# Hybrid attention and scan kernel: the drive of the scan by transposing a scaled input, the border's order, and the bias of q, k, v in the weights

**Profile.** One profiled execution on the slowest core, in us unless ns is written; L12 is line 12 of the kernel. 1 busy time (PEld: TensorE's weight loads), 2 busy tenths in 40 slices (PEclk: granted clock), 3 DMA queues, 4 the chain that ended last, 5 costly groups with the idle time before them and its releaser, 6 DMA issues. The chain is left out here.

```text
span 1467.7 us, 19284 instructions
## 1 busy us (share of the span) xinstructions
PE 1243.6 (85%) x6505; PEld 752.8 (51%) x6505; DVE 1057.6 (72%) x1671; ACT 856.1 (58%) x1781; POOL 409.5 (28%) x348
## 2 busy tenths in 40 slices
PE   3886889898999989898999989898899989876874
PEld 1343346553665446653656446554656446534643
DVE  0755558877886888967886878967886887855644
ACT  2542677567664767657573766657574766436531
POOL 2010005420354005420254005430254004422541
PEclk9986899999999999999999999999999999986995
DMA  2000001100110002100010001101010002101110
GB/s 69 1 8 0 1 30 59 36 1 30 29 56 17 31 1 58 44 1 30 23 57 23 18 13 58 44 1 30 22 51 22 30 1 58 37 0 44 51 29 7
DMA packets 31409, 41.24 MB, mean 28 GB/s; under 512 B 4617, under 2 KB 14674, under 8 KB 31314
## 3 DMA queue, kind: packets, MB, share of 16 engines
q1 hardware_dynamic: 31314, 40.02, 9.0%
HBM read 37.65 MB, written 2.36 MB: 27 GB/s over the span
## 5 line engine op out<-in xcount | busy, mean ns | idle before, releaser
L608 POOL TENSOR_TENSOR read<-state,c_row 128x1024 f32<-128x1024 f32 x128 | 301.6, 2363 | 338.3 <-DVE state L1118 85.1
L1118 DVE TENSOR_TENSOR_SCAN state<-decay,bank 128x512 f32<-128x512 f32 x256 | 298.7, 1205 | 88.1 <-PE bank L1426 81.9
L1426 PE MATMUL bank<-diagonal,dtu_t 128*128 128x128 f32 x2048 | 274.1, 288 | 55.4 <-DVE state L1118 51.4
L1426 PEld LDWEIGHTS bank<-diagonal,dtu_t 128*128 128x128 f32 x2048 | 256.9, 199 | 99.6 <-issue 85.8
L1442 PE MATMUL bank<-read,ident 128*128 128x512 f32 x512 | 244.4, 606 | 0.0
L690 ACT ACTIVATE decay<-dt,neg_a 128x510 f32<-128x510 f32 x256 | 169.5, 711 | 71.9 <-DVE state L1118 71.8
L701 ACT ACTIVATE diagonal<-ident,b_t 128x128 f32<-128x128 f32 x512 | 162.4, 390 | 29.1 <-PE bank L1426 29.1
L1366 PE MATMUL bank<-znt,omega 128*128 128x512 f32 x256 | 144.2, 646 | 29.4 <-ACT sqf L681 29.4
L1128 DVE TENSOR_TENSOR s_sb<-bank,causal 128x512 f32<-128x512 f32 x128 | 87.8, 686 | 80.0 <-PE bank L1379 80.0
L1442 PEld LDWEIGHTS bank<-read,ident 128*128 128x128 f32 x512 | 93.7, 198 | 80.4 <-issue 78.9
L678 ACT ACTIVATE expf<-bank,minus_s,root2s 128x512 f32<-128x512 f32 x128 | 99.4, 777 | 60.3 <-PE bank L1366 59.2
(11 more groups left out here) (234 smaller groups left out, 1770.7 us busy)
## 6 DMA issues: line engine op xcount, KB each, us to landing
c_row<-c_rows SPq DMA_DIRECT2D x128, 256.0 KB, 3.2
xa<-x_dram SPq DMA_DIRECT2D x8, 256.0 KB, 3.6
out_dram<-x SPq DMA_DIRECT2D x8, 256.0 KB, 2.4
omega<-omega_t_dram SPq DMA_DIRECT2D x1, 512.0 KB
c_rows<-xdbl SPq DMA_DIRECT2D x8, 32.0 KB, 1.6
wqkv<-w_qkv_t_dram SPq DMA_DIRECT2D x1, 192.0 KB
state<-w_down_dram SPq DMA_DIRECT2D x1, 176.0 KB, 2.7
state<-w_gate_dram SPq DMA_DIRECT2D x1, 128.0 KB, 2.0
```

The costliest lines, as they stand in the source:

```text
L608: pool.tensor_tensor(read[:, s % STATE_BUFFERS], state[:, s % STATE_BUFFERS], c_row[:, s % C_BUFFERS].unsqueeze(1).broadcast_to([P, DT, TO ...
L1118: dve.tensor_tensor_scan(state[:, s % STATE_BUFFERS, c], decay[:, s % 2, c].rearrange("p b t -> p (b t)"), bank[:, DRIVE_BANK + c], 0.0, A ...
L1426: last = pe.matmul(bank[:, DRIVE_BANK + c, t * P:(t + 1) * P], dtu_t[:, t, c * P:(c + 1) * P], diagonal[:, s % DIAGONALS, t], start=True, ...
```

**Old kernel.**

| what | before |
|---|---|
| time, median of 3 runs | 1472.12 us (1469.52 to 1475.14) |
| the profiled execution | 1469.62 us, span 1467.7 us |
| TensorE (PE) busy | 1243.6 us, 85%, 6505 instructions |
| VectorE (DVE) busy | 1057.6 us, 72% |
| ScalarE (ACT) busy | 856.1 us, 58% |
| GpSimd (POOL) busy | 409.5 us, 28% |
| mean granted clock of TensorE | 0.934 |

**Reference program.**

```python
x = x + attn_a(layernorm(x), ...)
x = x + ffn(layernorm(x), ...)
x = x + attn_b(layernorm(x), ...)
x = x + ffn(layernorm(x), ...)

# in attn_a
qkv = x @ w_qkv.T + b_qkv            # x is normed: its mean over channels is 0

# in attn_b, 256 inner channels, 16 states n
dt = softplus(dt @ dt_proj_w.T + dt_proj_b)
dA = exp(dt[..., None] * A)
dBu = (dt * u)[..., None] * Bm[:, :, None, :]     # the drive
h = dA_t * h + dBu_t                              # over time, for each state
y = einsum('lbdn,bln->bld', hs, Cm)
```

**Patch.** The drive is no longer `dtu_t` times a diagonal matrix. ScalarE multiplies `dtu_t` (tokens on the partitions, 256 channels wide) by the column of B, four activations of 128x256 instead of four of 128x128 for each state, and TensorE transposes the product into the same banks. The first two products of a group are made at slots 14 and 15 of the second half instead of 10 and 11, and the first drive is issued at slot 15 instead of 14. The bias of q, k, v is put into the weights once: the normed row is raised by one when it is copied out of PSUM, and the weights become W - (sum of W over channels)/128 + b/128, so the four bias matmuls of a turn go. At the border between the two halves `sum_states` is issued in another order, and ScalarE makes the features of the second pair ahead of the norm of the mixer.

```diff
-            def diagonal_in(gb, s):
+            def drive_by_token(gb, s):
 
                 act.wait_ge(b_t_done.sem, b_t_done.at(gb, 1))
-                act.wait_ge(drive_ps.sem, drive_ps.at(gb, max(s + 1 - DIAGONALS, 0) * DT))
+                act.wait_ge(dtu_t_done.sem, dtu_t_done.at(gb, DT))
+                act.wait_ge(drive_ps.sem, drive_ps.at(gb, max(s + 1 - DRIVES, 0) * DT))
                 for t in range(TILES):
-                    last = act.activation(diagonal[:, s % DIAGONALS, t], ident[:], ACT.Identity,
+                    last = act.activation(by_token[:, s % DRIVES, t], dtu_t[:, t], ACT.Identity,
                                           scale=b_t[:, t, s:s + 1])
-                last.then_inc(diagonal_done.sem, 1)
+                last.then_inc(by_token_done.sem, 1)
...
-                    act.activation(xnt_a[:], bank[:, 0], ACT.Copy).then_inc(xnt.sem, 1)
+                    act.activation(xnt_a[:], bank[:, 0], ACT.Identity, bias=1.0).then_inc(xnt.sem, 1)
...
-                if turn.has_mid and k in (10, 11):
-                    diagonal_in(mid, k - 10)
+                if turn.has_mid and k in (14, 15):
+                    drive_by_token(mid, k - 14)
...
                     features_in(turn.new, 0)
+                    features_in(turn.new, 1)
                 if turn.has_mid:
                     normalise(norm_b, turn.mid, x2, xn_b, layer=1)
-                if turn.has_new:
-                    features_in(turn.new, 1)
-                if turn.has_mid:
-
                     act.wait_ge(xnt_b_ps.sem, xnt_b_ps.at(turn.mid, 1))
...
+                if turn.is_first and k == 0:
+                    dve.wait_ge(bias_spread, 1)
+                    dve.tensor_tensor(wqkv[:], wqkv[:], bank[:, 7, 0:3 * C], ALU.add
+                                      ).then_inc(bias_folded, 1)
...
+            pe.matmul(bank[:, 7, 0:3 * C], minus_part[:], wqkv[:], start=True, stop=False)
+            pe.matmul(bank[:, 7, 0:3 * C], part[:], bqkv[:], start=False, stop=True
+                      ).then_inc(bias_spread, 1)
...
             def drive(gb, s):
 
-                pe.wait_ge(dtu_t_done.sem, dtu_t_done.at(gb, DT))
-                pe.wait_ge(diagonal_done.sem, diagonal_done.at(gb, s + 1))
+                pe.wait_ge(by_token_done.sem, by_token_done.at(gb, s + 1))
                 for c in range(DT):
                     scanned = half_done if c == 0 else state_done
                     pe.wait_ge(scanned.sem, scanned.at(gb, s))
                     for t in range(TILES):
-                        last = pe.matmul(bank[:, DRIVE_BANK + c, t * P:(t + 1) * P],
-                                         dtu_t[:, t, c * P:(c + 1) * P],
-                                         diagonal[:, s % DIAGONALS, t], start=True, stop=True)
+                        last = pe.transpose(bank[:, DRIVE_BANK + c, t * P:(t + 1) * P],
+                                            by_token[:, s % DRIVES, t, c * P:(c + 1) * P],
+                                            ident[:])
                     last.then_inc(drive_ps.sem, 1)
...
+                    if turn.is_first:
+                        pe.wait_ge(bias_folded, 1)
                     for t in range(TILES):
                         if QKV_BANKS[t] == 1:
                             pe.wait_ge(x1_done.sem, x1_done.at(mid, 1))
-                        pe.matmul(bank[:, QKV_BANKS[t], 0:3 * C], ones[:], bqkv[:], start=True,
-                                  stop=False)
                         pe.matmul(bank[:, QKV_BANKS[t], 0:3 * C], xnt_a[:, t * P:(t + 1) * P],
-                                  wqkv[:], start=False, stop=True).then_inc(qkv_ps.sem, 1)
+                                  wqkv[:], start=True, stop=True).then_inc(qkv_ps.sem, 1)
...
-                if turn.has_mid and k == 14:
+                if turn.has_mid and k == 15:
                     drive(mid, 0)
...
-                    if turn.has_old and k > 1:
-                        sum_states(old, k - 2)
+                    if turn.has_old:
+                        for s in SUMS[k]:
+                            sum_states(old, s)
                     attention_rest(turn, k)
-                if turn.has_old:
-                    sum_states(old, STATES - 2)
                 if turn.has_new:
                     project(new, 1)
                 if turn.has_old:
+                    sum_states(old, STATES - 2)
+                if turn.has_old and not turn.has_new:
                     sum_states(old, STATES - 1)
...
+                    if turn.has_old and turn.has_new and k == 0:
+                        sum_states(old, STATES - 1)
...
+SUMS = ((), ()) + tuple((s,) for s in range(11)) + ((11, 12), (), (13,))
```

More of the change, by code:

```diff
@@ L54 @@
 C_BUFFERS = 4
-DIAGONALS = 2
+DRIVES = 2
 DRIVE_BANK = 4
@@ L129, in build @@
         bqkv = sb("bqkv", [1, 3 * C])
-        ones = sb("ones", [1, P])
+        part = sb("part_of_channels", [1, P])
+        minus_part = sb("minus_part_of_channels", [P, P])
         wout = sb("wout", [P, C])
@@ L196, in build @@
         dtu_t = sb("dtu_t", [P, TILES, INNER])
-        diagonal = sb("diagonal", [P, DIAGONALS, TILES, P])
+        by_token = sb("drive_by_token", [P, DRIVES, TILES, INNER])
         dt_abs, dt_pos = half_x, tanh_x
@@ L225, in build @@
         scaled = sem("weights_scaled")
+        bias_spread = sem("qkv_bias_spread")
+        bias_folded = sem("qkv_bias_folded")
         class Norm:
@@ L370, in build @@
         dtu_t_done = events("b_dtu_t", DT)
-        diagonal_done = events("b_diagonal_of_b", STATES)
+        by_token_done = events("b_drive_by_token", STATES)
         dt_ps = events("b_dt_in_psum", DT)
@@ L506, in _ @@
             for tile, value in ((ident, 0.0), (causal, 1.0), (minus_half, -0.5),
-                                (plus_half, 0.5), (ones, 1.0)):
+                                (plus_half, 0.5), (part, 1.0 / C), (minus_part, -1.0 / C)):
                 pool.memset(tile[:], value).then_inc(built, 1)
@@ L892, in body @@
                     if turn.has_old and k + 2 < STATES:
-                        diagonal_in(turn.old, k + 2)
+                        drive_by_token(turn.old, k + 2)
                     attention_rest(turn, k)
@@ L1739 @@
 LOADS = 16
-BUILT = 8 + 2 + 3 + 2 + 1
+BUILT = 9 + 2 + 3 + 2 + 1
 DERIVED = 9
```

**After the run.** Run time went down by 3.8%.

| what | changed kernel | before |
|---|---|---|
| time, median | 1416.65 us of 5 runs (1410.00 to 1417.86) | 1471.48 us of 5 runs |
| ratio | 0.962, 95% interval 0.960 to 0.965 | |
| the profiled execution | 1410.0 us, span 1408.2 us | 1469.6 us, span 1467.7 us |
| TensorE busy, instructions | 1124.4 us, 5421 | 1243.6 us, 6505 |
| VectorE busy | 1065.5 us, 76% | 1057.6 us, 72% |

What follows compares the result with a forecast made beforehand. TensorE was taken to bound the drive half, with VectorE the largest load after the change. Drive-half and border gains less ScalarE's charge came to net 9 us over eight turns, 72 us: 1472 becomes 1400 us, range 1360 to 1438.

Steps and rivals of the forecast that it cites:

- the largest load: Drive half: TensorE falls from 74.4 to about 58 us, leaving VectorE's 64.7 us largest and capping the loss at 15.3 us.
- the gain of 8 us a turn in the stretch with the drives: Drive half: 8 us taken, somewhat less than the 11.7 us VectorE waited for drives there.
- 16.2 were forecast: TensorE's work in the drive half: 12.9 us less from 15 states' drives, about 3.3 us from the bias matmuls.
- not 9: Whole turn: net gain of 9 us, in each of eight turns with drives.
- The border: Between the halves of a turn: projecting and scoring ahead of the sums gives back about 2 us.
- The bias: Drive stretch: dropping the four bias matmuls takes about 3.3 us more off TensorE.
- 6 to 7 us more in the stretch: ScalarE's wider products in the drive stretch: 0.43 us more per state, reaching about 56 of 72 us, off the path.
- The 1 us a turn charged for the later first product: End of a turn: ScalarE's first products now come after the transposed input, charged 1 us a turn.
- The way to slower: Drive half: TensorE idles oftener, clock falls from 0.96 to about 0.65, 5 us more a turn, near 1510 us; slower 0.04.

**Why the prediction was right, and which terms were off.**

The forecast was 1400 us within 1360 to 1438; the kernel took 1416.65 us, 55 us less than before where 72 were forecast.

**The main cause.** In the kernel before, each of the eight 32-bit products of a drive is two matrix instructions; a transpose is one. A drive fell from 1.95 to 1.04 us, the drives of the kernel from 274.1 to 162.3 us. With the transposes alone turned back into multiplications by the identity, and ScalarE's product, the order and the bias left as changed, the kernel took 1459.0 us against 1416.65: 42 of the 55 us hang on the transposes, with half the matrix instructions. Of the 12 us that this kernel keeps, the trace shows 13 ahead of the turns with drives, where the bias matmuls are gone; six turns give 3 more, and 5 are lost behind them. The Trainium skill says in "Perfetto Trace Analysis", section "Transposes", that logical transposes should be issued as transposes, since "Transposes have special mux logic to skip arithmetic for transposes"; the trace agrees with the advice, 8 instructions and 1.04 us against 16 and 1.95 us for the same data. One instruction takes 295 ns as a transpose and 293 ns as a multiplication, so what the trace shows is their number; skipped arithmetic is not shown by any run here.

**The new limit.** The prediction said that VectorE would become the largest load of the half of a turn with the drives, and cap the gain. It is the largest load: busy 76.3 of 83.9 us there, TensorE 67.5. As a cap it explains only a part. With half of VectorE's scans left out its work in that half fell by 13.4 us, and the half by 2.8 us on average over six turns (84.8 to 82.0); the whole kernel took 1380.8 us, and in its profiled execution 14.6 of the 37.5 us gained lie in the last turns. With half of TensorE's summing left out the kernel took 1414.0 us, no less than the changed one: the drive half lost 1.0 us, and the other half of a turn, with the attention heads, grew by 2.1 us at a lower granted clock. What holds the drive half near 80 us is open.

**The term that was mis-sized** is the gain of 8 us a turn in the stretch with the drives. TensorE's work there fell nearly as worked out (82.4 to 67.5 us in one turn, 14.9 us where 16.2 were forecast), but the half shrank by 4.7 us on average over six turns (89.5 to 84.8), since VectorE's waits did not go as far as assumed. The prediction took 8 us as somewhat less than the 11.7 us that VectorE waited for drives in one stretch of 80 us. Over five turns it waited 9.4 us a turn, and 5.0 us a turn are left: 4.4 us went, close to the 4.7 us of the half. With the head half (76.0 to 74.5 us) a turn lost 6.2 us, not 9.

**The border.** The prediction gave 2 us a turn to projecting and scoring ahead of the sums. With the old order put back alone the kernel took 1412.0 us; no gain from the new order can be seen. From the first projection to the first scores it did go from 8.7 to 5.2 us, but the sum of 2.0 us that was held back runs behind the scores instead, and six turns took 957.7 us with the old order against 955.5.

**The bias.** The prediction took 3.3 us a turn off TensorE and counted it in the same stretch. In steady turns it brings no time: with the bias matmuls back, six turns took 951.5 us against 955.5. What it brings comes from a place that the prediction left out, the first two turns: there no scan runs beside the projection and each pair of bias instructions took 1.64 us instead of 0.91, and the first transposes of `dtu` (the scan's input), in the second turn, start 13 us earlier without them. As a whole the kernel with the bias back took 1421.0 us; 4 us, not resolved from zero by the intervals.

**ScalarE.** The prediction charged it 6 to 7 us more in the stretch, off the path. It rose by 8.3 us in one drive half (55.3 to 63.7 us, with eight more of its activations in that half), and stayed off the path: with the product cut back to 128 columns the kernel took 1414.6 us. The 1 us a turn charged for the later first product was not measured by itself; the cut product also shortens ScalarE's work at that place, and gave nothing.

**The clock.** The way to slower, a clock of 0.65 in the drive half, did not come: the granted clock there is 0.96 before and after. The Trainium skill says in "TensorE: Matmul & The Clock Gate", section "Part 4: PE-mode transpose", that a transpose "doesn't count as PE-busy the same way". Here all matrix instructions of the drives became transposes, and the clock of that half stayed at 0.96; over the whole kernel it went from 0.934 to 0.917, and was 0.924 with the transposes turned back into multiplications. So about a hundredth of the clock hangs on the transposes in this mix. A smaller cost goes with the clock: the half with the heads takes 72.9 us at 0.98 and 75.5 us at 0.93 with VectorE busy 56.9 and 56.8 us. In six turns it took 72.9 us twice and 74.7 to 75.6 us four times.

**What to carry to other kernels.**

Where a 32-bit matmul only scales and turns its operand, scale on an engine that has time and transpose: half the matrix instructions for the same result. Before taking the whole of a saving on the busiest engine, look how far behind it the next one is; here 14.9 us of TensorE's work in a turn's first half bought 6.3 us in one turn and 4.7 us on average, and the next 7 us of it bought 1 us there and cost 2 us in the other half at a lower granted clock. Nor did the next engine give much alone: 13.4 us off VectorE bought 2.8. And look at the turns in which the pipeline fills: work that is hidden in the steady turns lies bare there, and in the second turn it ran at a granted clock of 0.50.

**What the runs showed of the hardware.**

An operation of VectorE can last much longer when an operation of GpSimd runs beside it. With the scans halved, the quantiser's operation (L1003) fell into GpSimd's product (L611). VectorE, then GpSimd, from that kernel's timeline:

```profile
555.78 1.88 DVE L1003 TENSOR_SCALAR a_ffn_magic<-a_ffn_h 128x704 uint32<-128x704 uint32 x1
```

```profile
554.92 2.36 POOL L611 TENSOR_TENSOR read<-state,c_row 128x1024 f32<-128x1024 f32 x1 [3.95 <-DVE a_ffn_h L995]
```

It took 1.88 us and ended 0.4 us behind the product. Of its 17 executions in that kernel, the 14 that met a product took 1.88 or 1.89 us, the other three 0.52 or 0.53. In the changed kernel those 14 begin near a product's end and take 0.80 to 0.82. 22.5 us of the 134 us that the scans had lost came back in this way, so an experiment that takes work away can move another operation into contention. With less matrix work the granted clock of TensorE was lower too: with half of the sums left out it was 0.87 over the kernel against 0.92, with half of the scans left out on both sides of the comparison 0.88 against 0.91 and 0.92, and in the first case the half with the heads rose to 77.0 us from 72.9 to 75.6.
